# A feed-forward stage of eight experts, written out eight times, becomes a loop over pairs of experts

## The chip, the cores and the metric

The kernel runs on one core of one Trainium2 chip. The core has TensorE (PE, matmul), VectorE (DVE), ScalarE (ACT), GpSimd (POOL) and SyncE (SP); each runs its own instruction stream, and they wait for each other through semaphores. The metric is the device time of one execution in microseconds (us).

## The reference

The input is a feature map of 2 x 256 x 32 x 32. One block of a network is computed: `x = x + attention(layernorm(x))`, then, per token (2,048 tokens of 256 channels), `t = t + ffn(layernorm(t))`. The feed-forward part is a mixture of eight experts; each token goes to the two with the highest gate:

```
gate = softmax(xt @ Wg);  topv, topi = top_k(gate, 2)      # 2 of 8 experts
for e in range(8):
    h  = gelu(xt @ W1[e] + b1[e])                          # 256 -> 1024
    ye = h @ W2[e] + b2[e]                                 # 1024 -> 256
    out = out + ye * scores[:, e:e+1]                      # 0 where e wasn't chosen
```

All of it is float32 in and out.

## The kernel before

Up to about 184 us the kernel computes the attention, the second layernorm and the routing. The routing sorts tokens by expert into blocks of 128 rows, and makes a table of rows. The feed-forward stage then works on **tiles** of two blocks (256 tokens); where an expert has an odd number of blocks, its first tile is a **wide** one of three. The numbers are known only when the kernel runs. With this input there are 17 tiles: experts 0 to 7 have 3, 3, 1, 3, 1, 2, 1 and 3 of them, and experts 0 and 5 begin with a wide one.

What an expert has to know is in one integer per expert, `bounds`: the tile after its last one (times 4), whether it begins wide, whether it has more tiles than one. Each engine loads this word into a register (`expert_bounds`, a value load) and then branches: `If(odd)` the wide first tile, `Else` the narrow first tile, and `If(more)` a loop `Fori` over the other tiles. The first tile of an expert also splits the weights of the next expert (`split`, below).

For precision each float32 operand is split into a high and a low part of PE's fast format, and a product is three matmuls (high x high, low x high, high x low). One tile:

- POOL gathers the rows of the tile after next into xg by three indirect DMAs (`gather`), sets the index list of the results (idx_out, with y_free behind it), and adds the finished rows into the output by indirect DMAs.
- PE turns xg (`turn_x`, near the end of the tile before). ACT takes x_hi, DVE the rest x_lo.
- Layer 1, eight pieces j of 128 hidden units: PE multiplies (L1226 to L1228), ACT computes the gelu twice, once as h_raw and once rounded to h_hi (L783, L786), DVE makes the rest, h_lo (L1176).
- Layer 2, piece by piece and four pieces behind: PE multiplies h_hi and h_lo by the weights (L1541, L1543, L1545). Layer 2 of piece 0 needs the first h_lo, and PE comes to it after four pieces of layer 1.
- DVE adds the bias (y_sum, L1192), and when POOL has released y_out (y_free) it multiplies by the score (y_out, L1200). Only behind that in DVE's stream stands the next tile's first h_lo.

In the first tile of an expert, ACT copies the next expert's weights to w_hi and DVE subtracts to w_lo, a piece behind each j (L796, L1183). The weights lie in two buffers, of even and of odd experts; SP loads them two experts ahead.

The order on each engine is that of the code. In Python the loop `for e in range(E)` writes the stage out eight times on each engine: on PE about 720 instructions for each expert: the wide first tile about 270, the narrow one 220 and the tile loop's body 220, of which one of the first two is jumped over. ACT and DVE load all eight words ahead of their first tile (`experts = [expert_bounds(...) for e in range(E)]`); PE and POOL load each where the expert begins.

Of the kernel before, what the change touches and what calls it, by code (L numbers as in the profile page):

```python
# [52 lines left out]
def metaformer_kernel(nc, x_cn_d, x_tok_d, q1_d, q2_d, k1_d, k2_d, v_d, o_d, aff_d, og_d, ob_d,  # L53
                      wg_d, w1_d, b1_d, w2_d, b2_d, out_d):
    ctx = ExitStack()
    with ctx:
# [32 lines left out]
        b1t = sb("b1t", [P, E * HJ])  # L89
        x1 = sb("x1", [P, NBLK, C])  # L90
# [135 lines left out]
        bias_loaded = sem("bias_loaded")  # L226
        w_loaded = [sem(f"w_loaded{i}") for i in range(2)]
# [124 lines left out]
        @block.sync  # L352
        def _(sp):
            for u in range(UNITS):
                b, h = divmod(u, 2)
                sp.dma_start(x_cn[:, :, u * UNIT:(u + 1) * UNIT],
                             x_cn_d[b, :, h * UNIT:(h + 1) * UNIT].rearrange("(k p) n -> p k n", p=P)
                             ).then_inc(x_loaded[u], 16)
            for dst, src in ((w_q1, q1_d), (w_k1, k1_d), (w_v, v_d), (w_g, wg_d)):
                sp.dma_start(dst[:, :, :], src.rearrange("(k p) o -> p k o", p=P)).then_inc(conv_loaded, 16)  # L360
            for dst, src in ((w_q2, q2_d), (w_k2, k2_d), (w_o, o_d), (aff, aff_d),
                             (og, og_d.partition_broadcast(P)), (ob, ob_d.partition_broadcast(P))):
                sp.dma_start(dst[:, :], src).then_inc(conv_loaded, 16)
# [13 lines left out]

            store_rows(0)

            sp.wait_ge(x1_ready, NBLK)  # L380
            sp.dma_start(out_d[0:TOK, :].rearrange("(i p) c -> p i c", p=P), x1[:, :, :]).then_inc(x1_stored, 16)
            store_rows(1)

            sp.wait_ge(lg_ready, NBLK // 2)
            load_expert(sp, 1)
            for e in range(2, E):

                sp.wait_ge(w_split, HJ * (e - 1))
                if e == 2:
                    sp.wait_ge(x_gathered, 16 * WIDE)  # L390
                load_expert(sp, e)


        @block.gpsimd
        def _(pool):
# [137 lines left out]
            t0, odd0 = 0, 0  # L533
# [30 lines left out]
            for e in range(E):  # L564
                t1, odd, more = expert_bounds(pool, e)

                odd1 = pool.value_load(bounds[0:1, 1, e:e + 1], min_val=0, max_val=E)
# [7 lines left out]
                t0 = t1  # L575
                odd0 = odd1

            pool.wait_ge(y_added, t1 * 32 + odd1 * 16 + 16)
            pool.wait_ge(x_gathered, (t1 + 2) * (16 * WIDE))
# [3 lines left out]
        def _(act):  # L583
# [192 lines left out]
            def tile(t, e, width, split):  # L776
                w = width * P
                for j in range(HJ):
# [3 lines left out]
                    bias = b1t[:, e * HJ + j:e * HJ + j + 1]  # L782
# [5 lines left out]
                    if split and e + 1 < E:  # L788
                        if j == 0:
                            act.wait_ge(w_loaded[(e + 1) % 2], 32 * ((e + 1) // 2 + 1))  # L790
# [5 lines left out]
                        act.activation(w_hi[(e + 1) % 2][:, c], w_raw[(e + 1) % 2][:, c], ACT.Copy  # L796
                                       ).then_inc(whi_done, 1)
                if not (split and e + 1 < E):
                    x_high(t + 1)
# [4 lines left out]
            experts = [expert_bounds(act, e) for e in range(E)]  # L804
            t0 = 0
            x_high(0)
            act.wait_ge(bias_loaded, 32)
            for e in range(E):
                t1, odd, more = experts[e]
                with act.If(odd):  # L810
                    tile(t0, e, WIDE, True)
                with act.Else():
                    tile(t0, e, 2, True)
                with act.If(more):
                    with act.Fori(t0 + 1, t1) as t:
                        tile(t, e, 2, False)
                t0 = t1
# [3 lines left out]
        def _(dve):  # L821
# [330 lines left out]
            dve.scalar_tensor_tensor(bounds[:, 0, :], before[0:1, 0, 1:], 4.0, flags[:, :], ALU.mult, ALU.add  # L1152
                                     ).then_inc(bounds_ready, 1)
            dve.tensor_copy(bounds[:, 1, :], before[0:1, 1, 1:]).then_inc(bounds_ready, 1)
# [8 lines left out]
            experts = [expert_bounds(dve, e) for e in range(E)]  # L1163
# [7 lines left out]
            def tile(t, e, width, split):  # L1171
                w = width * P
                for j in range(HJ):
# [4 lines left out]
                    if split and e + 1 < E:  # L1178
# [3 lines left out]
                        dve.wait_ge(whi_done, HJ * (e + 1) + j + 1)  # L1182
                        dve.tensor_tensor(w_lo[(e + 1) % 2][:, c], w_raw[(e + 1) % 2][:, c],  # L1183
                                          w_hi[(e + 1) % 2][:, c].bitcast(F32), ALU.subtract).then_inc(w_split, 1)
                if not (split and e + 1 < E):
                    x_low(t + 1)
# [12 lines left out]
                for i in range(width):  # L1199
                    ins = dve.tensor_scalar(y_out[:, i, :], y_sum[:, i, :], score[:, i, e:e + 1], None, ALU.mult)  # L1200
# [6 lines left out]
            t0 = 0  # L1207
            x_low(0)
            dve.wait_ge(bias_loaded, 32)
            for e in range(E):  # L1210
                t1, odd, more = experts[e]
                with dve.If(odd):
                    tile(t0, e, WIDE, True)
                with dve.Else():
                    tile(t0, e, 2, True)
                with dve.If(more):
                    with dve.Fori(t0 + 1, t1) as t:
                        tile(t, e, 2, False)
                t0 = t1
# [3 lines left out]
        def _(pe):  # L1223
# [298 lines left out]
            def layer1(t, e, j, width):  # L1522
# [3 lines left out]
                for k in range(KC):  # L1526
                    c = slice(k * H + j * P, k * H + (j + 1) * P)
                    ins = product3(banks[:, j % RING, 0:w], w_hi[e % 2][:, c], w_lo[e % 2][:, c], x_hi[:, k, 0:w],
# [3 lines left out]
            def layer2(t, e, j, width):  # L1532
# [4 lines left out]
                for i in range(width):  # L1537
# [3 lines left out]
                    pe.matmul(out, h_hi[:, j, r], w_hi[e % 2][:, c], start=j == 0 and i < 2, stop=False,  # L1541
                              skip_group_check=width == WIDE)
                    pe.matmul(out, h_hi[:, j, r], w_lo[e % 2][:, c], start=False, stop=False,  # L1543
                              skip_group_check=width == WIDE)
                    ins = pe.matmul(out, h_lo[:, j, r], w_hi[e % 2][:, c], start=False, stop=j == HJ - 1,  # L1545
# [3 lines left out]
            def tile(t, e, width, new):  # L1549
# [3 lines left out]
                for j in range(RING):  # L1553
                    layer1(t, e, j, width)
                if new:
                    pe.wait_ge(w_split, HJ * (e + 1))
                for j in range(RING, HJ):
                    layer2(t, e, j - RING, width)
                    layer1(t, e, j, width)
                turn_x(t + 1)  # L1560
                for j in range(HJ - RING, HJ):
                    layer2(t, e, j, width)
# [8 lines left out]
            t0 = 0  # L1571
# [3 lines left out]
            for e in range(E):  # L1575
                t1, odd, more = expert_bounds(pe, e)
                with pe.If(odd):
                    tile(t0, e, WIDE, True)
                with pe.Else():
                    tile(t0, e, 2, True)  # L1580
                with pe.If(more):
                    with pe.Fori(t0 + 1, t1) as t:
                        tile(t, e, 2, False)
                t0 = t1
# [28 lines left out]
```

## Time and profile before

| | us |
|---|---|
| median of 3 runs | 455.39 (454.73 to 457.83) |
| profiled execution, its own time | 449.75 |
| its span, first to last instruction | 448.0 |
| PE busy | 386.2 (86%) |
| DVE, ACT, POOL busy | 270.5, 248.7, 171.7 |
| instructions recorded | 8,182 |
| mean granted clock of PE | 0.917 of full |

An engine is busy while one of its own instructions runs. Register operations, branches, waits and value loads run on the engine's sequencer and are not counted as busy; rows of the sequencers carry a q (DVEq, PEldq). "issue" as a releaser means that the engine waited for nothing that the profile shows. The granted clock is the share of PE's full clock that it was given.

### The profile page before, as it was taken

To read this page: it belongs to the slowest core of one execution; us is meant where nothing else is said; L and a number is where in the kernel's file an instruction comes from. 1 tells how busy PE (TensorE), PEld (TensorE's weight loads), DVE (VectorE), ACT (ScalarE), POOL (GpSimd) and SP (SyncE) were. 2 spreads that over 40 slices of the span, in tenths; PEclk is the share of its full clock that TensorE was granted. 3 is DMA by queue.
4 is the path that set the end of the run, shared out by engine and by line. 5 is a ranking of instruction groups with operands and counts; after the bars stand their busy time and mean duration, and the time that the engine had idled before them with its cause. 6 is when DMAs were issued, how large, how long until landed. Compare 5 with 4: busy or idle time off the path is not lost.

```text
span 448.0 us, 8182 instructions
## 1 busy us (share of the span) xinstructions
PE 386.2 (86%) x2532; PEld 344.2 (77%) x2532; DVE 270.5 (60%) x656; ACT 248.7 (56%) x522; POOL 171.7 (38%) x272
## 2 busy tenths in 40 slices
PE   8999978997999747899999997679999999789970
PEld 6644556886788735799989997679999999789960
DVE  3579478698788996275457345646438754724430
ACT  3257557656525753384567455466557955655530
POOL 2000000003035665306645655415555446635553
PEclk9999999999995555899999998869999999989995
DMA  8930000000020754708324623445433724322333
GB/s 255 319 134 1 0 2 0 1 0 1 0 78 18 235 168 179 246 5 247 63 50 119 170 44 64 152 101 166 119 53 53 232 40 74 52 37 45 55 50 33
DMA packets 28631, 41.01 MB, mean 92 GB/s; under 512 B 2592, under 2 KB 23456, under 8 KB 28448
## 3 DMA queue, kind: packets, MB, share of 16 engines
q1 hardware_dynamic: 20544, 27.51, 18.5%
q0 software_dynamic: 8032, 12.82, 16.7%
q8 instruction: 28, 0.46, 0.4%
q14 instruction: 27, 0.22, 0.1%
HBM read 30.95 MB, written 9.37 MB: 90 GB/s over the span
## 4 chain that ended last, share of the span: by engine, by line
PE 41%; issue 8%; POOL 5%; DVE 2%; ACT 1%; DVEq 1%; DMA 1%; POOLq 0%; ACTq 0%
PE banks L1541 7%; PE banks L1545 6%; PE banks L1543 6%; PE banks L1226 6%; PE banks L1228 6%; PE banks L1227 6%; POOL xg L514 4%; PE banks L1518 3%; DVE h_lo L1176 1%; DVE y_sum L1192 1%; PE banks L1574 1%; DMA xg<-xn_rows,idx_in 1%; DVE y_out L1200 1%; ACT h_hi L786 0%; POOL out_rows L560 0%
## 5 line engine op out<-in xcount | busy, mean ns | idle before, releaser
L783 ACT ACTIVATE h_raw<-banks,b1t 128x256 f32<-128x256 f32 (+1 forms) x136 | 67.1, 494 | 94.6 <-PE banks L1228 88.8
L1176 DVE TENSOR_TENSOR h_lo<-h_raw,h_hi 128x256 fp32r<-128x256 f32 (+1 forms) x136 | 59.5, 444 | 72.7 <-ACT h_hi L786 71.0
L1541 PE MATMUL banks<-w_hi,h_hi 128*128 128x256 f32 x288 | 84.1, 292 | 6.4 <-DVE h_lo L1176 6.4
L1226 PE MATMUL banks<-x_hi,w_hi 128*128 128x256 f32 (+1 forms) x272 | 81.6, 300 | 8.8 <-issue 8.8
L1228 PE MATMUL banks<-x_hi,w_lo 128*128 128x256 f32 (+1 forms) x272 | 80.6, 296 | 4.8 <-issue 4.8
L1545 PE MATMUL banks<-w_hi,h_lo 128*128 128x256 f32 x288 | 81.6, 283 | 0.0
L1543 PE MATMUL banks<-w_lo,h_hi 128*128 128x256 f32 x288 | 81.6, 283 | 0.0
L1227 PE MATMUL banks<-x_lo,w_hi 128*128 128x256 f32 (+1 forms) x272 | 80.8, 297 | 0.0
L560 POOL DMA_INDIRECT out_rows<-y_out,idx_out x36 | 61.0, 1694 | 34.0 <-DVE y_out L1200 26.4
L514 POOL DMA_INDIRECT xg<-xn_rows,idx_in x57 | 56.5, 991 | 27.8 <-POOL idx_in L509 16.2
L786 ACT ACTIVATE h_hi<-banks,b1t 128x256 fp32r<-128x256 f32 (+1 forms) x136 | 66.8, 491 | 0.0
L1226 PEld LDWEIGHTS banks<-x_hi,w_hi 128*128 128x128 f32 x272 | 54.3, 200 | 14.6 <-issue 14.4
L1541 PEld LDWEIGHTS banks<-w_hi,h_hi 128*128 128x128 f32 x288 | 55.2, 192 | 8.6 <-DVE h_lo L1176 8.6
L1543 PEld LDWEIGHTS banks<-w_lo,h_hi 128*128 128x128 f32 x288 | 55.3, 192 | 0.0
L1545 PEld LDWEIGHTS banks<-w_hi,h_lo 128*128 128x128 f32 x288 | 55.2, 192 | 0.0
L1228 PEld LDWEIGHTS banks<-x_hi,w_lo 128*128 128x128 f32 x272 | 54.3, 200 | 0.0
L1227 PEld LDWEIGHTS banks<-x_lo,w_hi 128*128 128x128 f32 x272 | 54.3, 200 | 0.0
L451 POOL TENSOR_TENSOR rt<-rstd_i,rhv 128x4 f32<-128x4 f32 x12 | 2.7, 224 | 104.5 <-DVE rstd_i L990 103.8
L1183 DVE TENSOR_TENSOR w_lo<-w_raw,w_hi 128x512 fp32r<-128x512 f32 x56 | 38.6, 688 | 1.1
L796 ACT ACTIVATE w_hi<-w_raw 128x512 fp32r<-128x512 f32 x56 | 36.7, 655 | 0.0
L673 ACT ACTIVATE pt_hi<-banks 128x512 fp32r<-128x512 f32 x32 | 17.5, 595 | 20.8 <-PE banks L1355 20.8
L509 POOL COPY idx_in<-row_in 128x3 uint32 (+1 forms) x19 | 4.4, 232 | 60.7 <-PE banks L1518 57.0
(221 smaller groups left out, 706.2 us busy)
## 6 DMA issues: line engine op xcount, KB each, us to landing
w_raw<-in_w SPq DMA_DIRECT2D x16, 1024.0 KB
xn_rows<-xn SPq DMA_DIRECT2D x2, 1056.0 KB, 5.1
x_cn<-in_x_cn SPq DMA_DIRECT2D x4, 512.0 KB, 5.9
x<-in_x_tok SPq DMA_DIRECT2D x1, 2048.0 KB, 10.2
out_rows<-x SPq DMA_DIRECT2D x1, 2048.0 KB, 10.7
b2b<-in_b SPq DMA_DIRECT2D x1, 1024.0 KB, 4.7
xg<-xn_rows,idx_in POOLq DMA_INDIRECT x57
out_rows<-y_out,idx_out POOLq DMA_INDIRECT x36
```

The costliest lines, as they stand in the source:

```text
L514: pool.indirect_dma_start(xg[:, i, :], None, xs_d, bass.IndirectOffsetOnAxis(ap=idx_in[:, i:i + 1], axis=0)).then_inc(x_gathered, 16)
L560: pool.indirect_dma_start(out_d, bass.IndirectOffsetOnAxis(ap=idx_out[:, i:i + 1], axis=0), y_out[:, i, :], None, compute_op=ALU.add).then ...
L783: act.activation(h_raw[j % RING][:, 0:w], banks[:, j % RING, 0:w], ACT.Gelu, bias=bias)
L786: act.activation(h_hi[:, j, 0:w], banks[:, j % RING, 0:w], ACT.Gelu, bias=bias).then_inc(gelu_done, 1)
L1176: dve.tensor_tensor(h_lo[:, j, 0:w], h_raw[j % RING][:, 0:w], h_hi[:, j, 0:w].bitcast(F32), ALU.subtract).then_inc(h_split, 1)
L1183: dve.tensor_tensor(w_lo[(e + 1) % 2][:, c], w_raw[(e + 1) % 2][:, c], w_hi[(e + 1) % 2][:, c].bitcast(F32), ALU.subtract).then_inc(w_spli ...
L1226: pe.matmul(out, a_hi, b_hi, start=start, stop=False)
L1227: pe.matmul(out, a_hi, b_lo, start=False, stop=False)
L1228: return pe.matmul(out, a_lo, b_hi, start=False, stop=stop)
L1541: pe.matmul(out, h_hi[:, j, r], w_hi[e % 2][:, c], start=j == 0 and i < 2, stop=False, skip_group_check=width == WIDE)
L1543: pe.matmul(out, h_hi[:, j, r], w_lo[e % 2][:, c], start=False, stop=False, skip_group_check=width == WIDE)
L1545: ins = pe.matmul(out, h_lo[:, j, r], w_hi[e % 2][:, c], start=False, stop=j == HJ - 1, skip_group_check=width == WIDE)
```

## The change

On PE, ACT and DVE the eight copies become one loop `Fori(0, E // 2)` over pairs, whose body is written for two experts (n = 0 and 1), so that the two weight buffers stay constants of the code. POOL gets a loop over the eight experts. Since the expert's number is now a register:

- each engine loads the expert's word where the expert begins; the word also holds the first tile now (times 128), so that nothing is carried from round to round;
- DVE addresses the output bias and the score by a register; ACT copies the expert's eight bias columns to b1e first and waits for the copy;
- the last expert also runs the code that splits "the next expert's" weights: it splits what is in the buffer, and SP releases it by an increment of w_loaded;
- DVE has one more small operation where it makes the bounds.

The core of the diff, with the lines of POOL, of parameter lists and of buffers' indices left out:

```diff
@@ -337,9 +339,11 @@
         def expert_bounds(eng, e):
-            word = eng.value_load(bounds[0:1, 0, e:e + 1], min_val=4, max_val=4 * TMAX + 3)
-            return word // 4, word % 4 // 2, word % 2
+            word = eng.value_load(bounds[0:1, 0, bass.ds(e, 1)], min_val=4, max_val=132 * TMAX + 3)
+            why = "VectorE counts at most TMAX tiles"
+            first = nc.s_assert_within(word // 128, 0, TMAX - 1, skip_runtime_bounds_check_because=why)
+            after = nc.s_assert_within(word % 128 // 4, 1, TMAX, skip_runtime_bounds_check_because=why)
+            return first, after, word % 4 // 2, word % 2
...
+            sp.wait_ge(w_split, HJ * (E - 1))
+            sp.sem_inc(w_loaded[0], 32)
...
@@ scalar
-                    bias = b1t[:, e * HJ + j:e * HJ + j + 1]
+                    bias = b1e[:, odd, j:j + 1]
-                    if split and e + 1 < E:
+                    if split:
...
-            experts = [expert_bounds(act, e) for e in range(E)]
-            t0 = 0
             x_high(0)
             act.wait_ge(bias_loaded, 32)
-            for e in range(E):
-                t1, odd, more = experts[e]
...
+            with act.Fori(0, E // 2) as pair:
+                for n in range(2):
+                    e = pair * 2 + n
+                    t0, t1, odd, more = expert_bounds(act, e)
+                    act.activation(b1e[:, n, :], b1t[:, bass.ds(e * HJ, HJ)], ACT.Copy).then_inc(b1_ready, 1)
+                    act.wait_ge(b1_ready, e + 1)
+                    with act.If(odd):
+                        tile(t0, pair, n, WIDE, True)
+                    with act.Else():
+                        tile(t0, pair, n, 2, True)
+                    with act.If(more):
+                        with act.Fori(t0 + 1, t1) as t:
+                            tile(t, pair, n, 2, False)
...
@@ vector
-            dve.scalar_tensor_tensor(bounds[:, 0, :], before[0:1, 0, 1:], 4.0, flags[:, :], ALU.mult, ALU.add
+            then(dve.scalar_tensor_tensor(flags[:, :], before[0:1, 0, 1:], 4.0, flags[:, :], ALU.mult, ALU.add))
+            dve.scalar_tensor_tensor(bounds[:, 0, :], before[0:1, 0, 0:E], 128.0, flags[:, :], ALU.mult, ALU.add
                                      ).then_inc(bounds_ready, 1)
...
-            experts = [expert_bounds(dve, e) for e in range(E)]
...
                     ins = dve.tensor_tensor(y_sum[:, i, :], banks[:, 4 + i % 2, i // 2 * C:(i // 2 + 1) * C],
-                                            b2b[:, e * C:(e + 1) * C], ALU.add)
+                                            b2b[:, bass.ds(e * C, C)], ALU.add)
...
-                    ins = dve.tensor_scalar(y_out[:, i, :], y_sum[:, i, :], score[:, i, e:e + 1], None, ALU.mult)
+                    ins = dve.tensor_scalar(y_out[:, i, :], y_sum[:, i, :], score[:, i, bass.ds(e, 1)], None, ALU.mult)
...
+            with dve.Fori(0, E // 2) as pair:
+                for n in range(2):
+                    e = pair * 2 + n
+                    t0, t1, odd, more = expert_bounds(dve, e)
...
@@ tensor
-            for e in range(E):
-                t1, odd, more = expert_bounds(pe, e)
-                with pe.If(odd):
-                    tile(t0, e, WIDE, True)
...
+            with pe.Fori(0, E // 2) as pair:
+                for n in range(2):
+                    e = pair * 2 + n
+                    t0, t1, odd, more = expert_bounds(pe, e)
+                    with pe.If(odd):
+                        tile(t0, e, n, WIDE, True)
+                    with pe.Else():
+                        tile(t0, e, n, 2, True)
+                    with pe.If(more):
+                        with pe.Fori(t0 + 1, t1) as t:
+                            tile(t, e, n, 2, False)
```

Two places show what moved in the instruction streams. The first is DVE's stream between the last y_out of a tile loop and the first h_lo of the next expert, before (ISA is a fused register operation, REGISTER_ALU a single one):

```order
L1192 TENSOR_TENSOR y_sum<-banks,b2b 128x256 x2
L1200 TENSOR_SCALAR y_out<-y_sum,score 128x256 x2
L1217 ISA
L1217 COMPARE_AND_BRANCH
L1216 UNCONDITIONAL_BRANCH
L1212 ISA
L1212 COMPARE_AND_BRANCH
L1174 ISA
L1175 REGISTER_ALU
L1176 TENSOR_TENSOR h_lo<-h_raw,h_hi 128x384
```

The same place in the changed kernel, between the two experts of a pair:

```order
L1209 REGISTER_ALU
L1209 TENSOR_SCALAR y_out<-y_sum,score 128x256
L1209 ISA
L1209 TENSOR_SCALAR y_out<-y_sum,score 128x256
L1227 ISA
L1227 COMPARE_AND_BRANCH
L1226 UNCONDITIONAL_BRANCH
L342 ISA
L342 TENSOR_LOAD bounds
L342 ISA x2
L1222 ISA
L1222 COMPARE_AND_BRANCH
```

The value load with its address and its range check, which stood ahead of the stage, now stands behind y_out; behind the last row follow the counters and h_lo as before, and each y_out has a register operation ahead of it.

The second is the end of PE's stream: the last tile of the stage before, and the last of the pair's body now.

```order
L1545 MATMUL banks<-w_hi,h_lo 128x256
L1582 ISA
L1582 COMPARE_AND_BRANCH
L1581 UNCONDITIONAL_BRANCH
```

```order
L1554 MATMUL banks<-w_hi,h_lo 128x256
L1592 ISA
L1592 COMPARE_AND_BRANCH
L1591 UNCONDITIONAL_BRANCH
L1583 REGISTER_ALU
L1583 COMPARE_AND_BRANCH
```

Behind the tile loop there is now the pair's counter and a branch back to the start of the body, about 1,450 PE instructions earlier.

## Rows read from the trace of the kernel before

**Rows 1.** Waits of PE, 184 to 440 us: total, times, longest.

```profile
PE banks L1226 <- issue: 8.8, 3, 3.9
PE banks L1541 <- DVE h_lo L1176: 6.4, 11, 1.0
```

**Rows 2.** PE in order of time: start, duration, matmul, in brackets idle before.

```profile
271.66 0.58 PE L1226 MATMUL banks<-x_hi,w_hi 128*128 128x256 f32 x1 [2.90 <-issue]
...
287.40 0.38 PE L1226 MATMUL banks<-x_hi,w_hi 128*128 128x256 f32 x1 [1.95 <-issue]
...
294.05 0.37 PE L1228 MATMUL banks<-x_hi,w_lo 128*128 128x256 f32 x1 [4.78 <-issue]
...
393.64 0.38 PE L1226 MATMUL banks<-x_hi,w_hi 128*128 128x256 f32 x1 [3.95 <-issue]
```

**Rows 3.** PE's sequencer by line: ns min/median/max (L1577 wide or narrow, L1581 more, L1582 tile loop).

```profile
L1577 PEldq COMPARE_BRANCH  x10: 68/356/3402, 183.9 to 390.9; - x10
...
L1581 PEldq COMPARE_BRANCH  x8: 73/78/2322, 202.4 to 405.5; - x8
...
L1582 PEldq COMPARE_BRANCH  x9: 67/83/242, 214.4 to 431.6; - x9
```

**Rows 4.** Stretches: length, busy of PE, PEld, DVE, ACT, POOL, PEclk, DMA share, GB/s.

```profile
271.40:274.80 3.40, 3.14 (x14) 3.15 (x15) 0.75 (x3) 1.46 (x4) 2.00 (x2) 0.50 0.35 48
288.50:298.70 10.20, 5.42 (x26) 5.23 (x26) 3.96 (x8) 5.26 (x12) 3.79 (x4) 0.50 0.73 208
394.30:397.70 3.40, 3.40 (x18) 3.40 (x17) 0.85 (x2) 2.00 (x5) 2.78 (x4) 0.50 0.44 43
300.00:304.00 4.00, 4.00 (x37) 4.00 (x36) 3.07 (x6) 3.76 (x9) 0.00 (x0) 1.00 0.01 2
```

**Rows 5.** DMA queues that carry instructions: packets, MB, share of 16 engines.

```profile
q8 instruction: 28, 0.46, 0.4%
q14 instruction: 27, 0.22, 0.1%
```

**Rows 6.** Chain that ended last, from expert 3 to 4: start, us, what.

```profile
335.40 0.10 DVE y_out L1200
...
335.54 0.05 DVEq L1217
...
335.63 0.13 DVEq L1212
...
336.00 0.11 DVEq L1174
...
336.24 0.44 DVE h_lo L1176
...
336.72 0.39 PE banks L1541
```

**Rows 7.** PE in order of time, as in Rows 2: waits for h_lo.

```profile
233.18 0.39 PE L1541 MATMUL banks<-w_hi,h_hi 128*128 128x256 f32 x1 [0.99 <-DVE h_lo L1176]
...
246.39 0.38 PE L1541 MATMUL banks<-w_hi,h_hi 128*128 128x256 f32 x1 [0.79 <-DVE h_lo L1176]
...
259.22 0.39 PE L1541 MATMUL banks<-w_hi,h_hi 128*128 128x256 f32 x1 [0.42 <-DVE h_lo L1176]
```

**Rows 8.** DVE's sequencer by line, as in Rows 3 (L341 the value load).

```profile
L341 DVEq TENSOR_LOAD <-bounds x8: 297/298/554, 175.8 to 180.4; - x8
L341 DVEq FUSED_REGOPS  x8: 183/183/220, 176.4 to 180.7; - x8
...
L1174 DVEq ALU_OP  x112: 40/40/47, 206.2 to 429.5; - x112
...
L1212 DVEq COMPARE_BRANCH  x10: 47/56/72, 184.6 to 392.4; - x10
```

**Rows 9.** ACT in order of time, first gelu of expert 1.

```profile
230.07 0.47 ACT L783 ACTIVATE h_raw<-banks,b1t 128x256 f32<-128x256 f32 x1 [2.80 <-PE banks L1228]
```

**Rows 10.** Waits of POOL, 184 to 440 us, as in Rows 1.

```profile
POOL idx_in L509 <- PE banks L1518: 56.3, 17, 10.1
```

More of the change, by code:

```diff
@@ L562, in tile @@
                 move_scores(t + 1)
-            for e in range(E):
-                t1, odd, more = expert_bounds(pool, e)
-                odd1 = pool.value_load(bounds[0:1, 1, e:e + 1], min_val=0, max_val=E)
+            with pool.Fori(0, E) as e:
+                t0, t1, odd, more = expert_bounds(pool, e)
+                wides = pool.value_load(bounds[0:1, 1, bass.ds(e, 1)], min_val=0, max_val=17 * E)
+                odd0, odd1 = wides // 16, wides % 16
                 with pool.If(odd):
@@ L574, in _ @@
                         tile(t, e, t * 2 + odd1, 2)
[L575 to L579, printed above, removed]
+            last = expert_bounds(pool, E - 1)[1]
+            wide = pool.value_load(bounds[0:1, 1, E - 1:E], min_val=0, max_val=17 * E) % 16
+            pool.wait_ge(y_added, last * 32 + wide * 16 + 16)
+            pool.wait_ge(x_gathered, (last + 2) * (16 * WIDE))
         @block.scalar
@@ L774, in x_high, with tile @@
                                ).then_inc(xhi_done, 1)
-            def tile(t, e, width, split):
+            def tile(t, pair, odd, width, split):
                 w = width * P
+                to = 1 - odd
                 for j in range(HJ):
@@ L787, in tile @@
                                    ).then_inc(gelu_done, 1)
-                    if split and e + 1 < E:
+                    if split:
                         if j == 0:
-                            act.wait_ge(w_loaded[(e + 1) % 2], 32 * ((e + 1) // 2 + 1))
+                            act.wait_ge(w_loaded[to], pair * 32 + 32 * (1 + odd))
                             act.wait_ge(l2_done, t * HJ + HJ)
@@ L795, in tile @@
                             x_high(t + 1)
-                        act.activation(w_hi[(e + 1) % 2][:, c], w_raw[(e + 1) % 2][:, c], ACT.Copy
-                                       ).then_inc(whi_done, 1)
-                if not (split and e + 1 < E):
+                        act.activation(w_hi[to][:, c], w_raw[to][:, c], ACT.Copy).then_inc(whi_done, 1)
+                if not split:
                     x_high(t + 1)
@@ L1151, in _ @@
             then(dve.scalar_tensor_tensor(flags[:, :], parts[0:1, 1, 1:], 2.0, many[:, :], ALU.mult, ALU.add))
-            dve.scalar_tensor_tensor(bounds[:, 0, :], before[0:1, 0, 1:], 4.0, flags[:, :], ALU.mult, ALU.add
+            then(dve.scalar_tensor_tensor(flags[:, :], before[0:1, 0, 1:], 4.0, flags[:, :], ALU.mult, ALU.add))
+            dve.scalar_tensor_tensor(bounds[:, 0, :], before[0:1, 0, 0:E], 128.0, flags[:, :], ALU.mult, ALU.add
                                      ).then_inc(bounds_ready, 1)
-            dve.tensor_copy(bounds[:, 1, :], before[0:1, 1, 1:]).then_inc(bounds_ready, 1)
+            dve.scalar_tensor_tensor(bounds[:, 1, :], before[0:1, 1, 0:E], 16.0, before[0:1, 1, 1:], ALU.mult, ALU.add
+                                     ).then_inc(bounds_ready, 1)
             dve.wait_ge(table_ready, 1)
@@ L1169, in x_low, with tile @@
                                   ALU.subtract).then_inc(x_split, 1)
-            def tile(t, e, width, split):
+            def tile(t, e, odd, width, split):
                 w = width * P
+                to = 1 - odd
                 for j in range(HJ):
@@ L1177, in tile @@
                                       ALU.subtract).then_inc(h_split, 1)
-                    if split and e + 1 < E:
+                    if split:
                         c = slice(j * PIECE, (j + 1) * PIECE)
@@ L1181, in tile @@
                             x_low(t + 1)
[L1182 to L1185, printed above, removed]
+                        dve.wait_ge(whi_done, HJ * e + (HJ + j + 1))
+                        dve.tensor_tensor(w_lo[to][:, c], w_raw[to][:, c], w_hi[to][:, c].bitcast(F32),
+                                          ALU.subtract).then_inc(w_split, 1)
+                if not split:
                     x_low(t + 1)
@@ L1206, in _ @@
             dve.sem_inc(y_weighted, 1)
-            t0 = 0
             x_low(0)
             dve.wait_ge(bias_loaded, 32)
[L1210 to L1219, printed above, removed]
+            with dve.Fori(0, E // 2) as pair:
+                for n in range(2):
+                    e = pair * 2 + n
+                    t0, t1, odd, more = expert_bounds(dve, e)
+                    with dve.If(odd):
+                        tile(t0, e, n, WIDE, True)
+                    with dve.Else():
+                        tile(t0, e, n, 2, True)
+                    with dve.If(more):
+                        with dve.Fori(t0 + 1, t1) as t:
+                            tile(t, e, n, 2, False)
         @block.tensor
@@ L1540, in layer2, with tile @@
                     out = banks[:, 4 + i % 2, i // 2 * C:(i // 2 + 1) * C]
-                    pe.matmul(out, h_hi[:, j, r], w_hi[e % 2][:, c], start=j == 0 and i < 2, stop=False,
+                    pe.matmul(out, h_hi[:, j, r], w_hi[odd][:, c], start=j == 0 and i < 2, stop=False,
                               skip_group_check=width == WIDE)
-                    pe.matmul(out, h_hi[:, j, r], w_lo[e % 2][:, c], start=False, stop=False,
+                    pe.matmul(out, h_hi[:, j, r], w_lo[odd][:, c], start=False, stop=False,
                               skip_group_check=width == WIDE)
-                    ins = pe.matmul(out, h_lo[:, j, r], w_hi[e % 2][:, c], start=False, stop=j == HJ - 1,
+                    ins = pe.matmul(out, h_lo[:, j, r], w_hi[odd][:, c], start=False, stop=j == HJ - 1,
                                     skip_group_check=width == WIDE)
                 ins.then_inc(l2_done, 1)
-            def tile(t, e, width, new):
+            def tile(t, e, odd, width, new):
                 pe.wait_ge(x_split, t + 1)
@@ L1570, in _ @@
             pe.wait_ge(bounds_ready, 2)
-            t0 = 0
             turn_x(0)
@@ L1574, in _ @@
                 pe.matmul(banks[:, 0, 0:P], ones[:, :], ones[:, :], start=True, stop=True)
-            for e in range(E):
-                t1, odd, more = expert_bounds(pe, e)
-                with pe.If(odd):
[L1578 to L1584, printed above, removed]
+            with pe.Fori(0, E // 2) as pair:
[3 more added lines that the diff above has]
+                    with pe.If(odd):
+                        tile(t0, e, n, WIDE, True)
+                    with pe.Else():
+                        tile(t0, e, n, 2, True)
+                    with pe.If(more):
+                        with pe.Fori(t0 + 1, t1) as t:
+                            tile(t, e, n, 2, False)
 def kernel(**inputs):
```

26 lines of the change are left out of this document (10 added, 16 removed).

## The prediction

> **What bounds the kernel now.** I read four views in this order: the waits of TensorE (PE), its order of time at the long gaps, the sequencer's own rows, and the chain that ended last. The 17 tiles of the feed-forward stage fill the span from 184 to 440 us. In it PE waits for only two things [rows 1]: for h_lo from VectorE (DVE), 6.4 us in 11 waits of at most 1.0, and for "issue", which means for nothing that another engine does. The issue waits are four gaps [rows 2]: 2.90 us before expert 2, 1.95 before expert 3, 4.78 eleven matmuls into expert 3, and 3.95 before expert 7; together 13.58 us. The sequencer's rows say what three of them are [rows 3]. A branch on PE takes some 0.07 to 0.4 us, but single ones at the line that chooses wide or narrow code took up to 3.40, and one that skips the tile loop took 2.32. These jump forward over code that isn't run. A queue of instruction packets belongs to it [rows 5]: 28 packets, 0.46 MB, so 16.4 KB each. The built program has about 7,350 PE instructions, 262 to a packet, so every packet of code was fetched once, from start to end. I take the four gaps to be waits for code: three at branches whose target was still under way, one at the end of a block whose successor came late.
>
> Each gap also costs clock. In three stretches, each behind a gap, PE was granted 0.50 of the clock, which is 1.2 instead of 2.4 GHz [rows 4]. At the full clock 37 matmuls took 4.00 us, 0.108 each. The slow stretches hold 14, 26 and 18 matmuls in 3.14, 5.42 and 3.40 busy us: 58 x 0.108 = 6.3 instead of 11.96, so 5.7 us lost. **What a perfect code supply is worth: 13.6 + 5.7 = 19.3 us.**
>
> **What the loop does to the code supply.** A round of PE's loop (a pair of experts) has 660 matmuls, each two instructions, and some 128 others: about 1,450, or 5.5 packets' worth. If PE keeps what it has fetched, rounds 2 to 4 need no packet at all, and the whole 19.3 us goes. Laid end to end the first round jumps to code that is at most one block ahead, so I charge it nothing. Whether PE keeps six or seven blocks, no row tells: the longest backward jump today is that of the tile loop, 221 instructions, and its nine branches took at most 0.242 us [rows 3]. The Trainium skill ("Runtime: NRT & Kernel Launch", Instruction fetch mechanics) speaks against the change: a taken branch whose target is outside the two-page window forces a fetch, and kernels do better unrolled. By that rule the sum is rival 1's and not this one. The forward branches that stalled agree with it.
>
> **What it adds on DVE.** Today DVE loads the eight experts' words ahead of the stage. Now each expert's word is loaded where the expert begins, behind the last y_out of the tile before and ahead of the first h_lo of the next. That place is on the path [rows 6]: y_out starts at 335.40, the loop branch, the If and two counters follow one by one, h_lo at 336.24, PE's second layer at 336.72. The sequencer does these after y_out's release, not while it waits, so every added step moves h_lo. Steps from [rows 8], with 0.035 us between neighbours as in [rows 6]:
> - every tile: y_out now waits in a counter operation (0.040 + 0.045) and has a fused register operation between its two halves (about 0.18 + 0.035): 0.30. In the nine transitions to a loop tile 2.7 us.
> - an expert in second place (1, 3, 5, 7): also address 0.18, load 0.298, range check 0.183 and a short assertion, with spacing 0.83, and two longer divisions 0.1: with the 0.30 about 1.2 us.
> - an expert in first place (2, 4, 6): also the round's counter, backward branch (0.056 and the jump) and a longer address operation, 0.3: 1.5 us.
>
> For expert 5, whose wide first tile leaves PE more work before it needs h_lo and which shows no gap now, I charge half, 0.7. So experts 1, 4, 5, 6 cost 1.2 + 1.5 + 0.7 + 1.5 = 4.9. Experts 2, 3 and 7 show no h_lo wait today because the code gaps cover it. Without them the wait appears whole: the ordinary 0.4 to 1.0 [rows 7], say 0.65 to 0.95, plus 1.2 or 1.5, so 2.15 each, 6.45. **Added on this path: 2.7 + 4.9 + 6.45 = 14.05 us.**
>
> **The rest.** The last expert now splits stale weights too, so that its first tile is like those of experts 0 to 6. What that does to the next tile is the difference between the h_lo wait after a splitting tile, 0.79, and after a plain one, 0.42 [rows 7]: +0.35. ScalarE (ACT) gets a load, a copy of eight biases and a wait on it per expert, about 1.1 us; it sits idle 2.80 us there [rows 9]. If that cover went, layer 1's first gelu would be late by the excess. GpSimd (POOL) loaded its words in the loop already; a few more register steps fall into its wait for PE's transposes, 56.3 us in 17 waits [rows 10]. PE's own header is one register step longer at a place where its queue just lasts; a lag of 0.2 to 0.5 us in layer 1 ends ahead of the later h_lo and costs nothing beside it. SP's added wait and increment have nothing behind them. The bounds take one more operation of DVE, ahead of the first gather's index, which waits for PE and ACT anyway; zero, at most 0.2. At the start of the stage DVE's and ACT's eight loads go, but the first gather's landing ends that wait: nothing.
>
> **The sum.** 19.3 gone, 14.4 added: 4.9 us faster. But six waits of PE now lie near 2 us, and the 1.95 us gap was followed by a slow stretch where waits up to 0.99 were not. A short stretch costs 5.7 / 3 to 1.5 us; between none and all six I take one: 3.4 us faster. The profiled execution was 449.75 us (span 448.0), so it would be 446.3. The median of the runs, 455.39, lies 5.6 above it; I take the difference from the median: **452 us**. The case's own range is 447 to 456 (no stretch and DVE's steps a third cheaper; all six stretches).
>
> **Rivals.**
> 1. *The loop doesn't end the fetching (slower).* The backward branch at PE's L1583, and behind it the jump into the narrow code of experts 2, 4 and 6, both miss. It decides if PE keeps fewer than six to seven blocks. Price: two such branches in a row cost 3.95 before expert 7 [rows 2], three times 11.85; the jump to expert 3 and expert 7 behind a single tile stays 1.95 each, 3.9; five slow stretches at 1.5, 7.5. That is 23.3 against 19.3 today, and the cover leaves 1.2 + 0.7 + 2.7 + 0.35 of DVE's cost, less the waits of 0.5 to 0.7 that experts 4 and 6 lose under it: +4 + 3.8 = 463. For: PE fetched everything in order and was late whenever it jumped. Against: no backward jump missed. The Trainium skill's rule above gives this case.
> 2. *PE keeps its code, DVE doesn't (slower).* The other engines' packets are 8.1 KB [rows 5], some 130 instructions; DVE's round has 318, ACT's 278, so three to four blocks. Missing at the backward branch costs PE's 2.1 to 2.3 us behind y_out, three times, with a slow stretch each: 3 x 3.8 = 11.4, so 463. No DVE branch took over 0.072 us so far [rows 8], but none went back far. The Trainium skill ("Advanced Engine Details and Errata", ISA Cache) gives 32 KB and 128 KB on TensorE: four and eight blocks of the sizes in the rows, by which both loops would just fit; it also says only two lines.
> 3. *DVE's added steps are hidden (faster).* If its sequencer ran on while y_out waits for POOL, only the three uncovered waits of 0.65 to 0.95 remain: 19.3 - 2.6 = 16.7, so 439. The chain speaks against it: the loop branch comes at 335.54, after y_out's start at 335.40 [rows 6]. Half of it, about 446, is what a fast run of luck with the clock and cheaper register steps would give.
>
> **Chances.** Forecast 0.50, rival 1 0.20, rival 2 0.17, rival 3 or half of it 0.13. The range 445 to 465 holds the forecast, both slower rivals with their bounds, and the near half of rival 3. About 1% (4.6 us) is what can be told from no change. The forecast's 3.4 lies inside it, with a third of its weight beyond: faster 0.17 + 0.13 = 0.30; slower four fifths of rivals 1 and 2, 0.31 and a little of the forecast, 0.33; within 0.37.
>
> **What would show it.** Right: PE branches at L1583 and L1587 of the changed kernel under 0.5 us in rounds 2 to 4, few instruction packets after the first round, no issue gap over 0.5 us, and waits for h_lo of 1.5 to 2.2 us at experts 1 to 7 but 5, 0.7 in the loops, with DVE's load between y_out and h_lo. Wrong: PE branches of 2 to 3 us three times (rival 1); DVE's new branch at L1218 long (rival 2); h_lo waits unchanged (rival 3). The forecast also falls if the half-clock stretches come behind every wait.

## The result and the profile after

The changed kernel is **slower: 469.67 us** (median of ten, 468.60 to 472.47) against 453.96 for the kernel before (median of ten, 448.83 to 458.13), a ratio of 1.039 with a 95% interval of 1.035 to 1.044. The ratios here and below leave out slow runs, those over 1.5% above the fastest of their kernel, and differ a little from the quotients of the medians. The prediction said 452, with a range of 445 to 465: it was wrong in size and in sign. The profiled execution took 470.82 us (span 469.1), 21.1 more than that of before; the medians lie 15.7 apart, since the profiled execution of before was one of its quickest.

TensorE (PE) first, in the views of [rows 1], [rows 3] and [rows 5]: its waits from 184 to 452 us (total, times, longest), its branches (ns min/median/max; L1583 is the pair's loop, L1587 the choice of wide or narrow, L1591 and L1592 the tile loop), and the instruction queues of the page.

```profile
PE banks L1550 <- DVE h_lo L1185: 31.8, 14, 6.8
...
PE banks L1550 <- issue: 2.4, 2, 1.9
...
PE banks L1235 <- issue: 0.6, 3, 0.2
```

```profile
L1583 PEldq COMPARE_BRANCH  x4: 83/212/216, 271.6 to 452.6; - x4
L1587 PEldq COMPARE_BRANCH  x10: 72/218/361, 184.6 to 410.8; - x10
L1591 PEldq COMPARE_BRANCH  x8: 71/82/210, 202.3 to 425.6; - x8
```

```profile
q8 instruction: 12, 0.20, 0.2%
q14 instruction: 27, 0.22, 0.1%
```

PE's half of the forecast came true. No branch on PE takes over 0.361 us where single ones took 3.40 and 2.32 [rows 3]; its packets fell from 28 to 12 [rows 5]; of 13.58 us of issue gaps [rows 2] the 0.6 at layer 1 are left. (The two issue waits at L1550, layer 2, belong to h_lo: VectorE, DVE, was itself between two steps there.) But the wait for h_lo went from 6.4 us to 31.8 + 2.4 = 34.2. In order of time (start, duration, in brackets idle before), these are the first tiles of experts 1, 2, 3, 4 and 6, and one of a tile loop:

```profile
235.56 0.38 PE L1550 MATMUL banks<-w_hi,h_hi 128*128 128x256 f32 x1 [2.21 <-DVE h_lo L1185]
...
263.76 0.38 PE L1550 MATMUL banks<-w_hi,h_hi 128*128 128x256 f32 x1 [1.16 <-DVE h_lo L1185]
...
283.43 0.58 PE L1550 MATMUL banks<-w_hi,h_hi 128*128 128x256 f32 x1 [6.80 <-DVE h_lo L1185]
...
299.84 0.39 PE L1550 MATMUL banks<-w_hi,h_hi 128*128 128x256 f32 x1 [1.94 <-issue]
...
347.64 0.58 PE L1550 MATMUL banks<-w_hi,h_hi 128*128 128x256 f32 x1 [6.41 <-DVE h_lo L1185]
...
400.65 0.58 PE L1550 MATMUL banks<-w_hi,h_hi 128*128 128x256 f32 x1 [6.49 <-DVE h_lo L1185]
```

Experts 2, 4 and 6, which begin a round of DVE's loop, stand out: 6.80 + 6.41 + 6.49 = 19.7 us. Experts 1, 3, 5 and 7 add up to 6.6 (2.21, 1.94, 0.50, 1.95), the nine tiles in tile loops to 8.0. The chain that ended last shows what happens at the start of a round (start, us, what; DVEq is DVE's sequencer, L1218 the pair's loop, L342 the word's load, L1222 the choice of wide or narrow):

```profile
275.99 0.08 DVE y_out L1209
...
276.48 0.07 DVEq L1218
276.55 2.77 issue
279.32 0.08 DVEq L1218
...
279.44 0.39 DVEq L342
...
280.34 0.07 DVEq L1222
280.41 2.31 issue
282.72 0.10 DVEq L1183
...
282.95 0.44 DVE h_lo L1185
...
283.43 0.58 PE banks L1550
```

Twice DVE stands still behind a branch whose own row is 0.07 us long: 2.77 us behind the backward branch, 2.31 behind the jump to the narrow code. At the start of expert 4 the two are 2.93 and 1.57, at expert 6 2.71 and 2.08. The chain runs through DVE alone here. From 245 to 452 us the DMA view counts 16 instruction packets on q14, the queue of the engines other than PE, and one on q8. Inside five of the six stalls a packet starts on q14; the sixth, the shortest at 1.57 us, has one that started some 0.2 us ahead of its branch.

The third change is in the clock. These are all stretches of half clock between the first microsecond of the stage and its end, in the columns of [rows 4]:

```profile
236.60:240.00 3.40, 3.40 (x18) 3.40 (x17) 3.27 (x7) 1.36 (x3) 2.13 (x3) 0.50 0.64 80
281.00:287.80 6.80, 4.37 (x20) 4.37 (x21) 4.29 (x10) 1.36 (x3) 0.41 (x2) 0.50 0.19 21
301.50:304.80 3.30, 3.30 (x18) 3.30 (x17) 2.71 (x6) 2.04 (x6) 1.56 (x3) 0.50 0.99 239
345.80:352.60 6.80, 4.96 (x23) 4.97 (x24) 4.87 (x10) 1.36 (x3) 0.21 (x2) 0.50 0.17 20
397.00:403.80 6.80, 3.15 (x14) 3.15 (x15) 3.63 (x8) 0.33 (x2) 1.95 (x3) 0.50 0.33 41
417.50:420.90 3.40, 3.40 (x19) 3.40 (x17) 3.40 (x7) 2.10 (x5) 2.28 (x3) 0.50 0.66 77
```

One lies at each of the six h_lo waits of about 2 us or more. They hold 112 matmuls in 22.59 busy us; at the full clock's 0.108 each, as in the prediction's working, that is 12.1, so 10.5 us are lost, 4.8 more than before.

Together, for the two profiled executions: 13.0 us of issue gaps gone, 27.8 of h_lo waits and 4.8 of clock added, +19.6 of the 21.1. The other 1.5 I have not assigned.

### The profile page after: what moved, and what is told of

Read it like the earlier page. It is cut to its first block, busy times and chain, and to the rows that moved or that the text cites. A ratio compares the mean times of both kernels' runs of the same rounds, so it can differ in the third digit from the quotient of the medians.

```text
span 469.1 us, 8492 instructions
## 1 busy us (share of the span) xinstructions
PE 391.2 (83%) x2532; PEld 348.0 (74%) x2533; DVE 273.3 (58%) x666; ACT 255.8 (55%) x539; POOL 172.6 (37%) x273
## 4 chain that ended last, share of the span: by engine, by line
PE 39%; issue 10%; POOL 4%; DVE 4%; DVEq 2%; DMA 1%; POOLq 1%
PE banks L1550 8%; PE banks L1554 7%; PE banks L1552 7%; PE banks L1235 5%; PE banks L1236 5%; PE banks L1237 5%; POOL xg L521 3%; PE banks L1527 3%; DVE y_sum L1201 2%; DVE h_lo L1185 1%; DVE y_out L1209 1%; DVEq L342 1%; DMA xg<-xn_rows,idx_in 1%; PE banks L1582 1%; DVEq L1227 0%
## 5 line engine op out<-in xcount | busy, mean ns | idle before, releaser
L790 ACT ACTIVATE h_raw<-banks,b1e 128x256 f32<-128x256 f32 (+1 forms) x136 | 66.8, 491 | 106.1 <-PE banks L1237 104.6
L1550 PE MATMUL banks<-w_hi,h_hi 128*128 128x256 f32 x288 | 87.0, 302 | 34.3 <-DVE h_lo L1185 31.8
L1550 PEld LDWEIGHTS banks<-w_hi,h_hi 128*128 128x128 f32 x288 | 57.4, 199 | 37.6 <-DVE h_lo L1185 34.7
L1552 PE MATMUL banks<-w_lo,h_hi 128*128 128x256 f32 x288 | 83.7, 291 | 0.0
L1554 PE MATMUL banks<-w_hi,h_lo 128*128 128x256 f32 x288 | 83.6, 290 | 0.0
L793 ACT ACTIVATE h_hi<-banks,b1e 128x256 fp32r<-128x256 f32 (+1 forms) x136 | 66.2, 487 | 0.0
L1552 PEld LDWEIGHTS banks<-w_lo,h_hi 128*128 128x128 f32 x288 | 57.6, 200 | 0.0
L1554 PEld LDWEIGHTS banks<-w_hi,h_lo 128*128 128x128 f32 x288 | 57.4, 199 | 0.0
L1192 DVE TENSOR_TENSOR w_lo<-w_raw,w_hi 128x512 fp32r<-128x512 f32 x64 | 44.0, 688 | 1.4
L803 ACT ACTIVATE w_hi<-w_raw 128x512 fp32r<-128x512 f32 x64 | 41.0, 641 | 0.0
```

The costliest lines, as they stand in the source:

```text
L790: act.activation(h_raw[j % RING][:, 0:w], banks[:, j % RING, 0:w], ACT.Gelu, bias=bias)
L793: act.activation(h_hi[:, j, 0:w], banks[:, j % RING, 0:w], ACT.Gelu, bias=bias).then_inc(gelu_done, 1)
L1192: dve.tensor_tensor(w_lo[to][:, c], w_raw[to][:, c], w_hi[to][:, c].bitcast(F32), ALU.subtract).then_inc(w_split, 1)
L1550: pe.matmul(out, h_hi[:, j, r], w_hi[odd][:, c], start=j == 0 and i < 2, stop=False, skip_group_check=width == WIDE)
L1552: pe.matmul(out, h_hi[:, j, r], w_lo[odd][:, c], start=False, stop=False, skip_group_check=width == WIDE)
L1554: ins = pe.matmul(out, h_lo[:, j, r], w_hi[odd][:, c], start=False, stop=j == HJ - 1, skip_group_check=width == WIDE)
```

## The experiments

**Theory A**: DVE does not keep its loop's code as PE does. A round of 318 instructions lies in four of its blocks of some 128 instructions; with the block fetched ahead it needs five, and it keeps four. So the backward branch and the jump behind it both find their target gone. Rivals: the waits come from the loops of ScalarE (ACT) or GpSimd (POOL) and DVE only shows them (B); a backward branch on DVE costs this wherever the code lies (C).

Where a round begins in a block is an estimate: 398 DVE instructions of the program stand ahead of it, and some 64 more, with which the moments fit at which packets come in the trace.

Eight kernels were run, in two groups. Ratios are to the kernel before, which ran beside them at 453.56 us in the first group and 453.73 in the second.

### DVE written out again

```
-            with dve.Fori(0, E // 2) as pair:
-                for n in range(2):
-                    e = pair * 2 + n
-                    t0, t1, odd, more = expert_bounds(dve, e)
+            experts = [expert_bounds(dve, e) for e in range(E)]   # ahead of x_low(0)
+            for e in range(E):
+                _, t1, odd, more = experts[e]
```

> VectorE alone goes back to eight experts written out with their words loaded ahead; TensorE, ScalarE and GpSimd keep their loops of the change. Theory A (VectorE's instructions don't stay near the engine over the backward branch, two stalls of 2.8 and 2.3 us per round): the waits of layer 2 for h_lo at the start of experts 2, 4 and 6 (6.80, 6.41, 6.49 us) fall to 1 to 2 us, those at experts 1, 3 and 7 (2.21, 1.94, 1.95) to about 1, since the words are loaded ahead, and the half-clock time in the feed-forward stage falls from 30.7 us to under 10: 469.7 - 15 - 3.5 - 8 = 443, between 438 and 449. The 1.0 to 1.2 us of the tile loops stay, if they are GpSimd's. Theory B (these waits come from ScalarE's or GpSimd's loops, and VectorE only shows them): they stay above 5 us, and the time above 464.

Measured: **439.14 us**, ratio 0.972 (0.964 to 0.980). The h_lo waits of PE fall to 10.5 us in 14, the longest 1.2, and behind its first 3 us the stage has half clock only from 426 us on, at its end. The waits at experts 2, 4 and 6 were DVE's; B falls. The tile loops' waits did not stay: their sum falls from 8.0 to 5.8 us (none over 0.86), where the kernel before has 4.2. So a part of them was DVE's, and a part is left.

### 84 empty instructions ahead of DVE's loop

```
             dve.sem_inc(y_weighted, 1)
+            for _ in range(84):
+                dve.engine_nop()
             x_low(0)
```

> The change with 84 empty instructions on VectorE ahead of its loop, in a stretch where it idles for more than that. Theory A, in the form that VectorE fetches blocks of 128 instructions and holds four, and that the 318 instructions of a round now lie in four blocks and with the block fetched ahead in five: 84 more move the start of the loop from 0.6 into a block to about 0.27, so that a round lies in three blocks, and the fourth is the one fetched ahead. Then nothing is fetched from round 2 on: the waits of 6.80, 6.41 and 6.49 us fall to about 2.1, as at experts 1, 3 and 7, three half-clock stretches of 6.83 us become 3.41 or vanish, and the time is 469.7 - 13.3 - 3.4 = 453, between 449 and 457. Theory C (the backward branch of VectorE's loop costs this wherever the code lies): no change, 467 to 472. Theory B (other engines): no change either.

Measured: **451.89 us**, ratio 0.999 (0.996 to 1.003): 17.8 us off the changed kernel by adding instructions that do nothing. The same place in the chain, at the start of expert 4 (L1220 and L1224 are the lines L1218 and L1222 of above):

```profile
336.06 0.08 DVE y_out L1209
...
336.56 0.07 DVEq L1220
336.63 0.22 issue
336.85 0.08 DVEq L1220
...
337.79 0.07 DVEq L1224
337.85 0.14 issue
337.99 0.10 DVEq L1183
...
338.22 0.43 DVE h_lo L1185
...
338.70 0.39 PE banks L1552
```

Behind the two branches now stand 0.22 and 0.14 us. From y_out to h_lo it is 2.16 us, where the changed kernel took 6.57 at expert 4 and 6.96 at expert 2. The DMA view from 245 to 440 us has no packet on q14. The waits of PE at experts 2, 4 and 6 are 2.04, 2.04 and 2.05. A backward branch as such costs nothing like this; C falls.

### 148 empty instructions

The same edit with 148.

> As the run with 84 empty instructions on VectorE, but with 148: 64 more, half a block. Theory A: the round begins about 0.77 into a block and lies in four blocks again, so the two stalls per round are back, the waits at experts 2, 4 and 6 are 5 to 7 us, and the time is 466 to 472. If the empty instructions helped by something else than where the code lies, such as by the time that they take, 148 help as much as 84: 449 to 457. Theory C: 467 to 472 for both.

Measured: **473.39 us**, ratio 1.047 (1.039 to 1.055), a little above the range expected. The waits at experts 2, 4 and 6 are back at 6.78, 6.50 and 6.43 us, and q14 has its 16 packets again from 245 to 455 us. So it is not the empty instructions' time that helped, but where they put the code.

### 64 more inside the loop

```
                     with dve.If(odd):
+                        for _ in range(64 * (1 - n)):
+                            dve.engine_nop()
                         tile(t0, e, n, WIDE, True)
```

on top of the 84.

> The run with 84 empty instructions ahead of VectorE's loop, and 64 more inside the loop, in the wide branch of the pair's first expert, which only expert 0 takes, where VectorE waits for ScalarE anyway. The round begins in the same place of a block, 0.27 in, but is 382 instructions long and reaches into a fourth block. Theory A with room for four blocks, one of them fetched ahead: both stalls per round are back, waits of 6 to 7 us at experts 2, 4 and 6, and 468 to 474 us. Rival (what counts is where in a block the round begins, or VectorE keeps more than four): 450 to 454.

Measured: **471.96 us**, ratio 1.043 (1.035 to 1.050). The round begins where it did in the run with 84, and yet the stalls are back, though from expert 1 on these 64 are only jumped over. The chain at the start of expert 4:

```profile
342.43 2.78 issue
345.21 0.08 DVEq L1220
...
346.31 0.07 DVEq L1224
346.37 1.80 issue
348.18 0.10 DVEq L1183
```

So neither the place where the round begins nor its length decides alone. How many blocks the round touches, by the estimate of where it begins, fits all four kernels: three are kept, four are not, with one more fetched ahead. That the oldest block is the one given up fits (two misses in a row, five packets per round), but no run singles it out.

### The loop on PE alone

DVE, ACT and POOL are written out over eight experts, as in the first experiment for DVE; the last expert splits no weights.

> TensorE alone keeps the loop over pairs; VectorE, ScalarE and GpSimd have eight experts written out, VectorE and ScalarE with their words loaded ahead as before the change, and the last expert splits no weights. Theory A: TensorE's issue gaps (13.6 us) stay away, and VectorE's path is that of the kernel before: 454 - 13.6 - 4 to 6 of half-clock time = 435 to 437, between 431 and 442. Rival (TensorE's own loop, its word load and its branch at the head of each expert, costs what the gaps cost): 448 to 456.

Measured: **435.78 us**, ratio 0.965 (0.957 to 0.972): 17.8 us faster than the kernel before. PE has no issue wait over 0.3 us and 8.3 us of h_lo, against 6.4 [rows 1]. The page's line of the granted clock, in tenths over 40 equal slices, for this kernel:

```profile
PEclk9999999999997555699999999999999999999995
```

From the 18th slice on, which begins at 184 us, no slice falls below 9 until the kernel ends. What the prediction called the worth of a perfect code supply, 19.3 us, is 17.8 here.

### POOL's loop moved too

```
+            for _ in range(70):
+                pool.engine_nop()
             pool.wait_ge(slots_ready, 1)
             pool.wait_ge(xs_stored, 32)
```

on top of the 84 on DVE, and in another kernel on top of DVE written out. In the tile loops of the changed kernel the wait for h_lo was 0.6 to 0.7 us longer than before in the four tiles that come second in their loop (1.16 against 0.42), and 0.42 longer over all nine, where the forecast had 0.30. The chain of a loop tile runs from POOL's index copy over the gathers and idx_out to y_out and h_lo, so that POOL could be a cause.

> The change with 84 empty instructions on VectorE, and 70 on GpSimd ahead of its first gather, where it waits. In the change GpSimd stands 0.40 us between two steps ahead of the gather in every loop tile, where it stood 0.07 before, and h_lo comes later by about as much. Theory D: a block edge of GpSimd's code lies inside its tile loop, and is crossed anew in each of nine loop tiles; 70 more instructions move the whole loop into one block. Then the waits for h_lo at loop tiles fall from 0.7 to 1.1 us to 0.4 to 0.7, and the time from 451.9 by 9 x 0.33 = 3 to 449, between 447.5 and 450.5. Rival: the added register steps on VectorE make up the whole 0.7 us, and GpSimd's stop is hidden: 451 to 453.

> VectorE written out for eight experts (439.1 us alone), and GpSimd's loop moved by 70 empty instructions. Theory D: the waits for h_lo at loop tiles fall from 0.54 to 0.86 us by a third of a microsecond, and the time to 436, between 434.5 and 437.5, level with the kernel that keeps the loop on TensorE alone (435.8). Rival: the 3.3 us between these two are ScalarE's added load and copy per expert: then it stays at 438 to 440.

Measured: **447.23 us** with DVE's loop, ratio 0.988 (0.983 to 0.993), and **435.60** with DVE written out, 0.963 (0.958 to 0.969). The chain at POOL's copy of the gather's indices, in the first loop tile of expert 1, first in the changed kernel and then with both paddings (start, us, what; the wait for PE ends just ahead of the first row):

```profile
256.90 0.16 issue
...
257.11 0.09 issue
...
257.23 0.36 POOL idx_in L516
```

```profile
258.43 0.05 issue
...
258.53 0.08 issue
...
258.64 0.17 POOL idx_in L516
```

From the wait's end to the copy's end it is 0.67 us and then 0.37, and so in all nine loop tiles (0.67 to 0.71, and 0.37). The times fell by 4.7 and 3.5 us where 3 was expected, the first 0.3 below its range. Of the 4.7, the waits of PE in the loop tiles give 1.8 (from a sum of 8.4 to 6.6 us; all but one now lie between 0.69 and 0.74), those at experts 1 to 7 give 1.8 as well (but for expert 5, 1.70 to 2.18 before, 1.67 to 1.82 now), which I had not counted, and the half clock in the stage falls from three stretches to two. With DVE written out the loop tiles' waits fell from 5.8 to 4.7 us in sum, 0.12 each where a third of a microsecond was expected, and those at experts' starts by 1.5: the time came as forecast, but only about a third of it in the tiles where it was forecast. What is shown is that the place of POOL's code costs it 0.30 us in every loop tile. That an edge between two blocks lies there is Theory D's reading; no run shows the edge by itself, and no packet came with it: the run with 84 has the long copies, and none on q14 from 245 us on. ScalarE's loop, with POOL's loop moved, costs nothing that shows: 435.60 with both, 435.78 with neither.

### Four experts to a round on PE

The kernel with the loop on PE alone, with `pe.Fori(0, E // 4)` and four experts in the body.

> The kernel that keeps a loop on TensorE alone, with four experts per round in place of two: two rounds of about 2,900 instructions, 11.3 of the fetched blocks of 256. If TensorE keeps all of that, the second round needs no instruction packet, its gaps end, and those of experts 2 and 3 are left, which were 2.90, 1.95 and 4.78 us in the kernel before: 436 + 9.6 + 4 of half-clock time = 449. If it keeps fewer than eleven blocks, the packets go on in the second round, and the jump back to expert 4 waits 2 to 4 us, as rival 1 of the prediction priced it: 452 to 458.

Measured: **453.96 us**, ratio 1.002 (0.997 to 1.007). From 325 to 430 us, in the second round, q8 brought 13 packets. The issue waits are back, 15.2 us in five. The second of these rows is the jump back to expert 4:

```profile
287.36 0.38 PE L1234 MATMUL banks<-x_hi,w_hi 128*128 128x256 f32 x1 [3.63 <-issue]
...
333.49 0.57 PE L1234 MATMUL banks<-x_hi,w_hi 128*128 128x256 f32 x1 [6.07 <-issue]
...
397.44 0.38 PE L1234 MATMUL banks<-x_hi,w_hi 128*128 128x256 f32 x1 [3.00 <-issue]
```

and one branch at the loop's line, L1582, took 3.75 us. This is the prediction's rival 1 with a longer body: PE keeps 5.7 blocks, and not 11.3.

## Why the prediction was wrong

- **What bounds the kernel: right.** It is the code for PE. With the loop on PE alone the gaps went, and with them the half clock.
- **"If PE keeps what it has fetched, rounds 2 to 4 need no packet at all": right.** The signs named for it on PE itself came (branches, packets, issue gaps). The rule of the Trainium skill that was set against it ("Runtime: NRT & Kernel Launch", Instruction fetch mechanics: a taken branch out of a two-page window forces a fetch) does not hold for PE in this trace: the pair's backward branches, over 5.7 blocks, took 0.216 us at most. On DVE the backward branch did wait for a fetch once a round lay in four blocks of 8 KB; three were kept.
- **The failed step** is the part of the sum that costs a round's start on DVE: "the round's counter, backward branch (0.056 and the jump) and a longer address operation, 0.3". It took for granted that DVE, too, keeps its code. Two stalls of 2.77 and 2.31 us stood there. The case was on the list as rival 2, at 0.17, and the reason for so low a chance was thin: "No DVE branch took over 0.072 us so far", though "none went back far". A row that can't show the case is no evidence against it. Counting blocks gave more: 318 instructions are 2.5 blocks of 128, but they lay in four, and one is fetched ahead. The page cited then (Trainium skill, "Advanced Engine Details and Errata", ISA Cache: 32 KB) fits the four blocks of 8 KB that the runs show on DVE. I read it as room for a loop of three to four blocks and left no room for the one ahead. Its other statement, two lines of 16 KB, or 256 instructions, would give the same 32 KB; the packets here are of 8 KB.
- **The price of rival 2 was too low, too.** It had one stall of 2.1 to 2.3 us per round, and 463. In each of the three rounds the next jump's target was late as well: two stalls, together 4.5 to 5.1 us, at a place where DVE had no slack. The range's upper end, 465, rested on that price.
- **The sign named for it was wrong.** The branch at L1218 did not become long; its rows stay at 0.072. The stall lies behind the branch, as "issue", before the next row. On PE the branch's own row is long [rows 3].
- **DVE's added steps: the right mechanism, and a sum that is right in part by luck.** With 84 empty instructions, that is with DVE keeping its code, PE waits 10.5 + 10.5 = 21.0 us for h_lo; the forecast's terms give 6.4 + 14.4 = 20.8. The waits at experts 1, 2, 3, 4, 6 and 7 are 1.70 to 2.18, where the forecast's terms give 2.0 to 2.2. But these 21.0 hold a cost that the forecast did not have: the place of POOL's loop. With that moved too, PE waits 17.4 us, the waits at these experts are 1.67 to 1.82, and the loop tiles are 0.27 worse than before on average, where the forecast had 0.30. So DVE's steps were charged some 3 us too much, most of it at the experts' starts, and POOL's place, for which the forecast had nothing, made up for it.
- **The clock: under-sized.** One short stretch was forecast, "between none and all six". Six waits near 2 us were followed by three in the run with 84 (10.1 us that hold 54 matmuls, so 4.3 lost, where 1.5 was forecast).
- **That this run's 451.89 lies on the forecast 452** fits a sum that described a kernel in which DVE keeps its code, but an agreement to 0.1 us is luck: the median it was set against, 455.39, was 1.8 above the 453.56 that ran beside this one, and the gain of 1.7 us (3.4 were forecast) can't be told from none, with a ratio of 0.999 (0.996 to 1.003).

The layers of the change, each between the medians of two kernels: PE's loop, -17.8 us (453.6 to 435.8). POOL's and ACT's loops with the last expert's splitting, +3.3 (439.1), all of it from the place of POOL's code, since 70 empty instructions on POOL take it back to 435.6. DVE's loop with its code kept, and with its word loads moved into it, +12.8 (451.9). DVE's code lost at each round, +17.8 (469.7).

## What to carry to other kernels

Ask of a loop, for each engine by itself, in how many of its blocks of code a round lies, counted from where it begins, and with the block fetched ahead; here rolling up the engine that starved for code was worth 17.8 us, and rolling up the others along with it cost between 11.4 us, with both places set, and 33.9. Where a loop must stay on an engine that keeps little code, its place can be set with empty instructions in a stretch in which the engine idles: 84 of them took 17.8 us off here, and 148 took none off. An added word load is better put where the engine waits than behind the wait that ends its tile; that is argued from the chain, as no run moved the loads alone.

## What the runs showed of the chip that I had not expected

- PE and DVE differ in what they fetch and keep: 16 KB a packet on PE with at least 5.7 packets' worth kept and fewer than 11.3; 8 KB on DVE, with a round in three blocks kept and one in four not (by the estimate of where the round begins).
- A jump to code that is gone costs DVE 1.6 to 2.9 us, and two such jumps can follow each other at once.
- The place of code can cost without any fetch: POOL's steps at the index copy took 0.67 us per loop tile in one place and 0.37 in another, with no packet from 245 us on. That it is the crossing from one block into another is not shown.
- Waits of PE of about 2 us were followed by a stretch at half the clock in three of six cases with 84 empty instructions, and in all three (experts 1, 3 and 7) in the changed kernel; in the run with 64 more inside the loop, one of 2.02 us was, and two of 1.92 and 1.94 were not. Those of up to 1.24 us with DVE written out were in no case.
